# A four-layer gated cross-attention stack on one core: attended rows read ahead of the score maxima, and a quantised FFN whose weights are quantised inside the norm block

## The chip, the cores and the metric

The kernel runs on one core of a Trainium2 chip. The metric is the device time of one execution in microseconds, of which the median of several runs is taken; lower is better. The profiler's record of one further execution gives the durations below. PE is the matrix engine (TensorE), DVE the vector engine, ACT the scalar engine, POOL the GpSimd engine, SP the engine that starts most transfers.

## The reference

Sixteen sequences of 128 tokens by 256 features pass four layers. Each adds a gated attention over a context and then a gated feed-forward network, both of a layer norm of `x`. The two parts touched here belong to the first layer:

```python
# attention: 32 heads of 8 features, rotary positions on q and k
logits = einsum('bqhd,bkhd->bhqk', q, k) / sqrt(8)
attn = einsum('bhqk,bkhd->bqhd', softmax(logits), v).reshape(b, n, 256) @ Wout + bout
x = x + tanh(g_xattn[0]) * attn

# feed-forward: activations per token to 8 bits, weights to -1, 0, 1 times a mean
def act_quant(x):    scale = 127 / clip(max|x|, 1e-5);  return clip(round(x * scale), -128, 127) / scale
def weight_quant(w): scale = 1 / clip(mean|w|, 1e-5);   return clip(round(w * scale), -1, 1) / scale
def bitlinear(x, w): return act_quant(x) @ weight_quant(w).T
h = silu(bitlinear(x, w1)) * bitlinear(x, w3)           # 704 hidden features
x = x + tanh(g_ffn[0]) * bitlinear(h, w2)               # x here is its layer norm
```

## The kernel before, in words

`build` runs a list `program` of stages, each a block with one instruction stream per engine and a barrier behind it. The streams meet through semaphores: each engine takes its instructions in order, and one that waits holds all behind it on that engine. All 16 batches stay in SBUF in `X`.

**`norm_block`** subtracts the mean and scales each batch into `XN` (line 358), and PE turns `XN` 128 columns at a time (line 416), so that ACT can write it transposed to `XNT` (line 426). With `kind="quant"` DVE first takes every token's largest value over all of `XN` (line 382), multiplies by 127 over it and adds the constant `MAGIC`, which rounds (line 388), clips (line 392) and subtracts `MAGIC` (line 393). The transposes wait for line 393, group by group of four batches.

**`small_attention`** with `kind="rope"` is the first layer's attention. Its work on one batch is cut into stages; `OFF` gives each stage an offset in slots, eight slots to a period, one batch a period, so that a period works on stages of several batches. `slot_ops` yields the stages of a slot in the order of the tuple `ORDER`, and each engine writes the stages that it takes part in by that order. Three stages matter here. `score`: PE multiplies two sets of four heads (line 746), DVE takes the maxima (line 997), and PE's next `score` waits for them (`s_max`). `turn_av`, in slots 2 and 3: PE transposes the weighted values of 16 heads each into one bank (line 814). `attended`, in the same slots: DVE divides them by their sums (lines 1039 and 1047), and frees the bank for the second `turn_av`, which waits for it (`o_tok`). In slot 2 both `score` and `attended` stand.

**`quant_block`** is the feed-forward network behind the quantising norm block. DVE sums the absolute weights (line 2244), PE adds over partitions (line 2178), DVE rounds, clips and converts all 4352 columns of weights to `WB` (lines 2254 to 2261), and PE waits for that (`gained`). Then a hardware loop of four turns takes four batches each: POOL copies the turn's activations to `XS` (line 2172), PE makes the first products of a batch (`gate_up`, line 2188, eight matmuls), ACT applies silu (line 2230), DVE multiplies and quantises the hidden row (`hidden`, lines 2266 to 2286), PE turns it (`turn_hidden`, line 2196), ACT copies it (`hidden_out`, line 2225), PE makes the second product (`project_down`, line 2203) and DVE adds it to `X` (`add_out`, line 2291). PE's order in a turn is `gate_up(0)`, then for each batch `gate_up(b + 1)`, `turn_hidden(b)`, `project_down(b)`. Every turn starts with two small DVE products of the scales, for which ACT waits.

Of the kernel before, what the change touches and what calls it, by code (L numbers as in the profile page):

```python
# [15 lines left out]
ALU = mybir.AluOpType  # L16
# [9 lines left out]
P = 128  # L26
# [54 lines left out]
def build(nc, x_in, ctxT_in, ctx_in, pos_in, mrow_in, mcol_in, gates_in, weights, wo_in, modb_in, experts_in, rows_in, rows_out, out):  # L81
    with ExitStack() as ctx:
# [23 lines left out]
        ZERO = sb("ZERO", [P, DIM])  # L106
        LNS, LNA = sb("LNS", [P, GROUP, 6]), sb("LNA", [P, GROUP, 2])
# [26 lines left out]
        quant_step = count("quant_step")  # L134
        modb_loaded = count("modb_loaded")
# [99 lines left out]
        named = dict(ln_var=ln_var, ln_power=ln_power, dve_step=dve_step, act_step=act_step, pool_step=pool_step, rstd_in=rstd_in, rstd_out=rstd_out,  # L235
# [11 lines left out]
        def first_block():  # L247
# [7 lines left out]
            with nc.Block() as block:  # L255
# [11 lines left out]
                def _(pool):  # L267
# [10 lines left out]
                    ch.step(pool.memset(ZERO[:, :], 0.0))  # L278
                    ch.settle()
# [48 lines left out]
        def norm_block(prefetch, kind="plain", tg=None, rows=None, loads=None, stats=False):  # L328
# [8 lines left out]
            XQT = XNT[:, 0, :].bitcast(BF16).rearrange("p (k t) -> p k t", k=KD)  # L337
            with nc.Block() as block:
# [8 lines left out]
                def _(dve):  # L347
# [32 lines left out]
                    if quant:  # L380
                        ch.settle()
# [8 lines left out]
                        for g in range(TURNS):  # L390
                            part = XN[:, g * GROUP:(g + 1) * GROUP, :]
                            ch.link(dve.tensor_scalar(part, part, MAGIC + 127.0, MAGIC - 128.0, ALU.min, ALU.max))
                            dve.tensor_scalar(part, part, MAGIC, None, ALU.subtract).then_inc(xn_ready.sem, 1)
                    ch.close()

                if stats:
                    @block.gpsimd
                    def _(pool):
                        for g in range(TURNS):
                            ln_rstd(pool, ln_var.at(0, g + 1), g * GROUP, GROUP).then_inc(ln_power.sem, 1)  # L400
                elif rms:
# [6 lines left out]
                def _(pe):  # L408
                    for g in range(TURNS):
# [11 lines left out]
                def _(act):  # L421
                    dst = XQT if quant else XNT
                    for g in range(TURNS):
                        for k in range(KD):
                            act.wait_ge(xnT_ps.sem, xnT_ps.at(g, k + 1))
                            act.copy(dst[:, k, g * GT:(g + 1) * GT], PS[2 * (g % 2) + k][:, :]).then_inc(xnT_sb.sem, 1)


        def small_attention(s, tg, NH, HD, kind, MODT=None):
# [49 lines left out]
            with nc.Block() as block:  # L479
# [1653 lines left out]
        def quant_block(s, tg):  # L2133
            begin(TURNS, dve_step=STEPS, act_step=STEPS, copied=1, gu_ps=GROUP, silu_done=GROUP, h_done=GROUP,
                  o_tok=GROUP, pT_ps=GROUP, pT_sb=GROUP, down_ps=GROUP, x_done=GROUP, rstd_in=1)
            begin(1, s_ps=1, s_sub=1, gained=1, p_exp=1)
            NCH = HID0P // P
            WB = tile("WB", [P, WIDTH[s]], BF16)
            XS = tile("XS", [P, KD, GT])
# [4 lines left out]
            XSB = XS[:, 0, :].bitcast(BF16).rearrange("p (k t) -> p k t", k=KD)  # L2144
            SG = tile("SG", [P, 2, HID0])
            H, Y = tile("H", [P, HID0])[:, :], tile("Y", [P, HID0])[:, :]
            HQ, HT = tile("HQ", [P, 2, HID0P], BF16), tile("HT", [P, 2, HID0P], BF16)
# [10 lines left out]
            wsum, wmean, wstep = STAT[:, 0:3], STAT[:, 4:7], STAT[:, 8:11]  # L2158
            cg, cu = STAT[:, 16:16 + GROUP], STAT[:, 24:24 + GROUP]
            hmax, hinv, hout = STAT[:, 32:33], STAT[:, 34:35], STAT[:, 36:38]  # L2160
            parts = (("w1", 0, KD * HID0), ("w3", KD * HID0, 2 * KD * HID0), ("w2", 2 * KD * HID0, WIDTH[s]))
            with nc.Block() as block:
# [5 lines left out]
                @block.gpsimd  # L2168
                def _(pool):
                    with pool.Fori(0, TURNS) as i:  # L2170
                        pool.wait_ge(gu_ps.sem, gu_ps.at(i, 0))
# [817 lines left out]
```

## Time and profile before

| | |
|---|---|
| median of 3 runs | 2657.47 us (2652.13 to 2659.86) |
| the profiled execution | 2646.94 us, span 2645.2 us |
| busy: PE, DVE, ACT, POOL | 2303.1, 1648.5, 1109.7, 693.7 us |
| mean granted clock of PE | 0.923 of full speed |
| first attention (`rope`) | about 28 to 327.5 us |
| quantising norm block | 328.7 to 352.2 us |
| `quant_block` | 352.5 to 480.7 us |

The profile names each instruction by line, engine, operation and tiles. A share of busy time is an average over stages: PE is busy for 15.2 of the 16.4 us of a period in the first attention, and for 63 of the 114 us of the quantised loop. What an edit is worth is read from its own stage.

### The profile page before, as it was taken

What the parts mean: (1) busy time and instruction counts of PE and PEld (TensorE: products, weight loads), DVE (VectorE), ACT (ScalarE), POOL (GpSimd) and SP (SyncE); (2) the same over time, 40 slices, a digit from 0 to 9 for tenths busy, and PEclk for the clock granted to TensorE, in tenths of its full rate; (3) what the DMA queues carried; (4) which work ended last, traced back from release to release, by engine and by line L of the source; (5) the groups of instructions that cost most, each with busy time, mean ns of one, the idle gap of its engine ahead of it and who ended that gap; (6) DMA issues with size and microseconds to landing.
All of it is one profiled execution on the core that took longest, in us unless ns stands there. A gap on an engine that the chain in (4) does not pass through costs nothing. (4 is left out here: it accounts for less than half of the span.)

```text
span 2645.2 us, 46716 instructions
## 1 busy us (share of the span) xinstructions
PE 2303.1 (87%) x16030; PEld 1853.8 (70%) x16031; DVE 1648.5 (62%) x3846; ACT 1109.7 (42%) x2327; POOL 693.7 (26%) x622
## 2 busy tenths in 40 slices
PE   5999835699999499989789999969949996989998
PEld 3666523599999377768779989958837775846667
DVE  5677576666667644456768878856756774522227
ACT  2555513344444155522367777742215662111221
POOL 2000000133232100022345555532145432510014
PEclk7999966799999699999999999989969996989999
DMA  2000030200000100000100000000000004121112
GB/s 84 6 6 4 6 121 0 106 5 9 8 5 1 64 1 1 1 6 1 67 30 5 10 5 1 1 34 1 1 4 6 6 3 168 74 98 46 46 42 82
DMA packets 36585, 77.11 MB, mean 29 GB/s; under 512 B 8801, under 2 KB 29921, under 8 KB 33330
## 3 DMA queue, kind: packets, MB, share of 16 engines
q1 hardware_dynamic: 33330, 66.36, 7.0%
q0 software_dynamic: 3072, 8.39, 0.9%
q8 instruction: 105, 1.72, 0.3%
q14 instruction: 78, 0.64, 0.1%
HBM read 58.22 MB, written 16.52 MB: 28 GB/s over the span
## 5 line engine op out<-in xcount | busy, mean ns | idle before, releaser
L997 DVE TENSOR_REDUCE nmax<-PS 128x4 f32<-128x512 f32 (+1 forms) x320 | 169.1, 578 | 172.4 <-PE PS L746 166.9
L1119 ACT ACTIVATE pT<-PS 128x512 f32<-128x512 f32 x256 | 150.0, 600 | 42.1 <-PE PS L769 40.9
L233 POOL TENSOR_TENSOR LNR<-LNV,MHALF 128x4 f32<-128x4 f32 (+4 forms) x48 | 41.4, 862 | 446.6 <-DVE LNV L227 445.6
L2644 PE MATMUL PS<-EXP_routed,XT_routed 128*128 x312 | 143.3, 603 | 2.3 <-DVE XT_routed L2721 2.3
L2032 ACT ACTIVATE H<-PS 128x512 f32<-128x512 f32 x64 | 38.2, 597 | 231.1 <-PE PS L1963 231.1
L416 PE MATMUL PS<-IDENT,xn 128*128 128x128 f32 x224 | 46.2, 396 | 92.4 <-DVE xn L358 48.8
L790 PE MATMUL PS<-pT,vs 128*32 128x128 f32 (+1 forms) x2048 | 123.9, 286 | 0.5 <-ACT avT L1129 0.4
L1251 POOL TENSOR_TENSOR WREG<-WREG,STAT 128x512 f32<-128x512 f32 x64 | 66.6, 1040 | 217.6 <-DVE STAT L1371 217.6
L614 POOL TENSOR_TENSOR hrstd<-hvar,MHALF 128x16 f32<-128x16 f32 x32 | 92.5, 2908 | 109.5 <-DVE hvar L961 109.5
L1101 ACT CAST qT<-PS 128x512 fp32r<-128x512 f32 x96 | 56.2, 586 | 153.2 <-PE PS L705 153.0
L1963 PE MATMUL PS<-XHI,WHI 128*128 128x512 f32 x256 | 102.3, 400 | 12.1 <-POOL WLO L2041 11.7
L416 PEld LDWEIGHTS PS<-IDENT,xn 128*128 128x128 f32 x224 | 42.8, 214 | 95.3 <-DVE xn L358 51.1
L2086 DVE TENSOR_TENSOR H<-H,PS 128x512 f32<-128x512 f32 x64 | 44.0, 687 | 98.7 <-ACT H L2032 98.2
L2727 DVE TENSOR_TENSOR H_routed<-H_routed,PS 128x512 f32<-128x512 f32 x39 | 26.8, 687 | 124.1 <-PE PS L2644 124.1
L1454 ACT CAST PHI<-PS 128x512 fp32r<-128x512 f32 x64 | 37.6, 587 | 158.5 <-PE PS L1328 158.5
L2644 PEld LDWEIGHTS PS<-EXP_routed,XT_routed 128*128 128x128 f32 x312 | 60.1, 194 | 62.6 <-issue 60.8
L1376 DVE TENSOR_REDUCE STAT<-PS 128x4 f32<-128x512 f32 x64 | 44.0, 687 | 93.3 <-PE PS L1317 93.1
L1963 PE MATMUL PS<-XHI,WLO 128*128 128x512 f32 x256 | 101.8, 398 | 0.0
L1963 PE MATMUL PS<-XLO,WHI 128*128 128x512 f32 x256 | 101.1, 395 | 0.0
L746 PEld LDWEIGHTS PS<-kT,qT 24*128 24x128 f32 (+1 forms) x1024 | 69.9, 194 | 38.3 <-issue 35.2
L1587 POOL TENSOR_TENSOR STAT<-STAT,MHALF 128x4 f32<-128x4 f32 x64 | 64.5, 1007 | 106.5 <-DVE STAT L1718 106.5
L1841 ACT ACTIVATE WREG<-PS,STAT 128x128 f32<-128x128 f32 x256 | 90.8, 374 | 2.5 <-DVE STAT L1751 2.5
(400 smaller groups left out, 7537.3 us busy)
## 6 DMA issues: line engine op xcount, KB each, us to landing
EXP_routed<-experts SPq DMA_DIRECT2D x8, 1536.0 KB, 11.5
WREG<-weights SPq DMA_DIRECT2D x4, 1536.0 KB, 8.1
rows_in<-ZERO SPq DMA_DIRECT2D x1, 4992.0 KB, 16.2
XG_routed<-rows_in SPq DMA_DIRECT2D x39, 128.0 KB, 2.0
rows_out<-Y_routed SPq DMA_DIRECT2D x39, 128.0 KB, 1.7
WREG<-weights SPq DMA_DIRECT2D x2, 2129.0 KB, 10.8
WREG<-weights SPq DMA_DIRECT2D x2, 2048.5 KB, 9.5
WREG<-wo SPq DMA_DIRECT2D x2, 2048.0 KB, 7.6
```

Source lines behind the costliest of these rows:

```text
L416: ins = pe.transpose(PS[2 * (g % 2) + k][:, b * P:(b + 1) * P], XN[:, g * GROUP + b, k * P:(k + 1) * P], IDENT[:, :])
L614: pool.tensor_tensor(hrstd[:, n, :], hvar[:, n, :], MHALF[:, 0:NH], ALU.pow).then_inc(rstd_out.sem, 1)
L746: ins = pe.matmul(PS[n % 2][:, c * P:(c + 1) * P], qT[rows, r, 4 * half + c, :], kT[rows, r, 4 * half + c, :], start=not causal, stop=True ...
L790: ins = pe.matmul(dst, v1[:, r, h, :], pT[:, u % PB, c * P:(c + 1) * P], start=True, stop=True, skip_group_check=True)
L997: ins = dve.tensor_reduce(dst, S[:, :, lo:hi], AX, ALU.max, negate=True)
L1101: act.copy(dst, PS[5][:, :]).then_inc(qkT_sb.sem, 1)
L1119: act.activation(pT[:, u % PB, :], PS[2 + u % 2][:, :], ACT.Exp, scale=float(HD) ** -0.5).then_inc(p_exp.sem, 1)
L1251: pool.tensor_tensor(pr, pr, psums[:, t % 2, :].unsqueeze(2).broadcast_to([P, 4, P]), ALU.mult).then_inc(p_norm.sem, 1)
L1587: pool.tensor_tensor(qrstd[:, t % 2, :], qvar[:, t % 2, :], MHALF[:, 0:4], ALU.pow).then_inc(rstd_out.sem, 1)
L1841: ins = act.activation(PR[:, t % 2, cols], PS[0][:, cols], ACT.Exp, bias=nmax[:, t % 2, c:c + 1], accum_out=psums[:, t % 2, c:c + 1])
L1963: ins = pe.matmul(bank[:, :], gate_or_up(wt, a, which, k, f), xt[:, t % 2, k, :], start=(k == 0 and m == 0 and not (mod and which == 0)), ...
L2644: ins = pe.matmul(bank[:, :], XT[:, c % 3, k, :], EXP[:, bass.ds(off + (which * GU + k * UH), UH)], start=(k == 0), stop=(k == KD - 1))
```

## The change

In the `rope` branch of `small_attention`, `attended` moves in `ORDER` from behind `turn_av` to just behind `turn_max`. The quantised layer becomes one function, `quant_layer`: its norm block now also quantises the weights. ACT sums absolute weights with an accumulating activation, scales and shifts them by `MAGIC`, POOL clips, ACT shifts back into `WB`; POOL also clears `HQ`. The transposed activations are shifted back by ACT while it copies them, in place of DVE's second pass. `quant_block` no longer loops: 16 batches stand in a row, PE reads the activations in place, and `gate_up` runs two batches ahead. A few one-column operations per batch are folded together. Two constants (`SHIFT`) are set in the first block, and `MOD_END` goes from 8 to 7, since the list of stages is one shorter.

```diff
@@ norm_block
                     if quant:
+                        dve.wait_ge(w_mean.sem, w_mean.at(0, 1))
+                        ch.link(dve.tensor_scalar(wmean, PS[7][:, 0:3], 1.0 / (HID0 * DIM), 1e-5, ALU.mult, ALU.max))
+                        dve.reciprocal(wstep, wmean).then_inc(w_step.sem, 1)
                         ch.settle()
                         ch.link(dve.tensor_reduce(aux[:, :], XN[:, :, :], AX, ALU.max, apply_absolute_value=True))
...
                         for g in range(TURNS):
                             part = XN[:, g * GROUP:(g + 1) * GROUP, :]
-                            ch.link(dve.tensor_scalar(part, part, MAGIC + 127.0, MAGIC - 128.0, ALU.min, ALU.max))
-                            dve.tensor_scalar(part, part, MAGIC, None, ALU.subtract).then_inc(xn_ready.sem, 1)
+                            dve.tensor_scalar(part, part, MAGIC + 127.0, MAGIC - 128.0, ALU.min, ALU.max).then_inc(xn_ready.sem, 1)
...
+                        pool.memset(HQ[:, :, :], 0.0)
+                        for n, (raw, _) in enumerate(parts):
+                            pool.wait_ge(w_round.sem, w_round.at(0, n + 1))
+                            pool.tensor_scalar(raw, raw, MAGIC + 1.0, MAGIC - 1.0, ALU.min, ALU.max).then_inc(w_clip.sem, 1)
...
+                        pe.wait_ge(w_abs.sem, w_abs.at(0, 1))
+                        pe.matmul(PS[7][:, 0:3], ONES[:, :], wsum, start=True, stop=True).then_inc(w_mean.sem, 1)
...
+                        act.wait_ge(w_loaded[qs].sem, 32)
+                        for n, (raw, whole) in enumerate(parts):
+                            ins = act.activation(whole, raw, ACT.Abs, accum_out=wsum[:, n:n + 1])
+                        ins.then_inc(w_abs.sem, 1)
+                        act.wait_ge(w_step.sem, w_step.at(0, 1))
+                        for n, (raw, _) in enumerate(parts):
+                            act.activation(raw, raw, ACT.Identity, scale=wstep[:, n:n + 1], bias=SHIFT[:, 0:1]).then_inc(w_round.sem, 1)
+                        for n, (raw, whole) in enumerate(parts):
+                            act.wait_ge(w_clip.sem, w_clip.at(0, n + 1))
+                            act.activation(whole, raw, ACT.Identity, bias=SHIFT[:, 1:2])
@@ small_attention
-                    ORDER = ("turn_max", "score", "score_t", "av", "turn_av", "attended", "copy_x", "add", "pad_max", "turn", "heads",
+                    ORDER = ("turn_max", "attended", "score", "score_t", "av", "turn_av", "copy_x", "add", "pad_max", "turn", "heads",
@@ quant_block
-                    with pool.Fori(0, TURNS) as i:
-                        pool.wait_ge(gu_ps.sem, gu_ps.at(i, 0))
-                        pool.tensor_copy(XSB[:, :, :], XQT[:, :, bass.ds(i * GT, GT)]).then_inc(copied.sem, 1)
...
-                    with pe.Fori(0, TURNS) as i:
-                        pe.wait_ge(copied.sem, copied.at(i, 1))
-                        gate_up(i, 0)
-                        for b in range(GROUP):
-                            if b + 1 < GROUP:
-                                gate_up(i, b + 1)
-                            turn_hidden(i, b)
-                            project_down(i, b)
+                    gate_up(0)
+                    gate_up(1)
+                    for b in range(BATCH):
+                        if b + 2 < BATCH:
+                            gate_up(b + 2)
+                        turn_hidden(b)
+                        project_down(b)
...
-                        ch.link(dve.tensor_scalar(hmax, hmax, 1e-5, None, ALU.max))
-                        ch.step(dve.reciprocal(hinv, hmax))
-
-                        ch.step(dve.tensor_scalar(hout[:, b % 2:b % 2 + 1], hmax, 1.0 / 127.0, wmean[:, 2:3], ALU.mult, ALU.mult))
-                        ch.settle()
-                        ch.step(dve.tensor_scalar(hinv, hinv, 127.0, None, ALU.mult))
-                        ch.step(dve.tensor_scalar(hout[:, b % 2:b % 2 + 1], hout[:, b % 2:b % 2 + 1], TG[:, tg:tg + 1], None, ALU.mult))
-                        ch.settle()
+                        ch.link(dve.tensor_scalar(hmax, hmax, 1e-5, 1.0 / 127.0, ALU.max, ALU.mult))
+                        ch.step(dve.tensor_scalar(hout[:, b % 2:b % 2 + 1], hmax, wgain, None, ALU.mult))
+                        ch.link(dve.reciprocal(hinv, hmax))
```

In the first attention, DVE's rows in the middle of a period read as follows before; `qp` and `kp` are the split queries and keys of a later batch, `nmax` the maxima of `score`, `otok` the attended rows.

```order
L924 CAST kp<-fresh 128x32x8 x2
L927 TENSOR_TENSOR kp<-fresh,kp 128x32x8
L997 TENSOR_REDUCE nmax<-PS 128x4 x2
L1039 RECIPROCAL rsum<-PS 128x16
L1047 TENSOR_TENSOR otok<-PS,rsum 128x128
L1039 RECIPROCAL rsum<-PS 128x16
L1047 TENSOR_TENSOR otok<-PS,rsum 128x128
L997 TENSOR_REDUCE nmax<-PS 128x4 x2
```

The same place of the change:

```order
L958 CAST kp<-fresh 128x32x8 x2
L961 TENSOR_TENSOR kp<-fresh,kp 128x32x8
L1073 RECIPROCAL rsum<-PS 128x16
L1081 TENSOR_TENSOR otok<-PS,rsum 128x128
L1031 TENSOR_REDUCE nmax<-PS 128x4 x2
L1073 RECIPROCAL rsum<-PS 128x16
L1081 TENSOR_TENSOR otok<-PS,rsum 128x128
L1031 TENSOR_REDUCE nmax<-PS 128x4 x2
```

The first division of the period (reciprocal and product) has moved from behind the pair of maxima to ahead of it; the second stands where it stood, and PE's rows are the same in both.

ACT's rows of the quantised layer before, from its norm block to the first silu (`SG`):

```order
L426 CAST XNT<-PS 128x512 x8
L338 UNCONDITIONAL_BRANCH
L2216 UNCONDITIONAL_BRANCH
L2218 UNCONDITIONAL_BRANCH
L2218 ISA
L2228 ISA
L2230 ACT_TABLE_LOAD
L2230 ACTIVATE SG<-PS,STAT 128x512
```

And of the change:

```order
L445 ACTIVATE WB,STAT<-WREG 128x1408 x2
L445 ACTIVATE WB,STAT<-WREG 128x1536
L449 ACTIVATE WREG<-WREG,SHIFT,STAT 128x1408 x2
L449 ACTIVATE WREG<-WREG,SHIFT,STAT 128x1536
L452 ACTIVATE WB<-WREG,SHIFT 128x1408 x2
L452 ACTIVATE WB<-WREG,SHIFT 128x1536
L458 ACTIVATE XNT<-PS,SHIFT 128x512 x8
L346 UNCONDITIONAL_BRANCH
L2244 UNCONDITIONAL_BRANCH
L2258 ACT_TABLE_LOAD
L2258 ACTIVATE SG<-PS,cg 128x512
```

Nine passes over the weights have come in ahead of the eight copies of `XNT`, and no load of a function table stands among them; the one ahead of silu stays.

## Rows read from the trace of the kernel before

**Rows 1.** The page's first row.
```profile
span 2645.2 us, 46716 instructions
```

**Rows 2.** PE's waits, 50 to 328 us: total us, times, longest.
```profile
PE PS L814 <- DVE otok L1047: 14.7, 14, 1.4
```

**Rows 3.** Timeline, one rope period: start us, duration us, instruction [idle before <- releaser].
```profile
134.45 0.43 DVE L927 TENSOR_TENSOR kp<-fresh,kp 128x256 fp32r<-128x256 f32 x1
...
135.03 1.29 DVE L997 TENSOR_REDUCE nmax<-PS 128x4 f32<-128x512 f32 x2
...
136.51 0.29 DVE L1047 TENSOR_TENSOR otok<-PS,rsum 128x128 f32<-128x128 f32 x1
...
136.95 0.63 PE L814 MATMUL PS<-IDENT,avT 128*128 128x128 f32 x4 [0.99 <-DVE otok L1047]
```

**Rows 4.** Stretches: us; busy PE, PEld, DVE, ACT, POOL; clock; DMA; GB/s.
```profile
134.36:150.78 16.42, 15.19 (x179) 10.94 (x175) 12.28 (x39) 9.41 (x18) 1.59 (x3) 1.00 0.02 5
167.28:185.43 18.15, 16.84 (x178) 12.08 (x175) 12.30 (x41) 9.43 (x18) 1.59 (x3) 0.91 0.02 5
```

**Rows 5.** Timeline, the quantised layer's norm block.
```profile
328.71 5.26 DVE L358 TENSOR_SCALAR xn<-X,LNM,LNR 128x256 f32<-128x256 f32 x16 [0.90 <-PEq L479]
...
339.24 4.29 DVE L388 TENSOR_SCALAR xn<-xn,rinv 128x256 f32<-128x256 f32 x16
...
345.04 6.52 PE L416 MATMUL PS<-IDENT,xn 128*128 128x128 f32 x32 [18.68 <-DVE xn L393]
...
350.46 1.77 ACT L426 CAST XNT<-PS 128x512 bf16<-128x512 f32 x3 [0.27 <-PE PS L416]
```

**Rows 6.** Timeline, `quant_block` up to its first product with `w3`.
```profile
352.76 1.04 POOL L2172 COPY XS<-XNT 128x1024 bf16 x1 [24.39 <-POOLq L338]
...
357.41 0.59 PE L2178 MATMUL PS<-STAT,ONES 128*128 128x3 f32 x2 [5.86 <-DVE STAT L2244]
...
366.96 4.68 PE L2188 MATMUL PS<-WB,XS 128*128 128x512 bf16 x16 [8.96 <-DVE WB L2261]
...
370.56 1.07 DVE L2266 SCALAR_TENSOR_TENSOR H<-PS,STAT,SG 128x512 f32<-128x512 f32 x2 [3.56 <-ACT SG L2230]
```

**Rows 7.** Timeline, `quant_block`, the first turn's last two batches.
```profile
383.42 1.36 PE L2188 MATMUL PS<-WB,XS 128*128 128x512 bf16 x8
...
384.95 1.41 POOL L2172 COPY XS<-XNT 128x1024 bf16 x1 [31.15 <-PE PS L2188]
385.50 1.24 DVE L2283 TENSOR_SCALAR Y<-Y 128x704 f32<-128x704 f32 x1
...
387.22 0.48 DVE L2291 SCALAR_TENSOR_TENSOR X<-PS,STAT,X 128x256 f32 x1
...
389.70 0.15 DVE L2274 TENSOR_SCALAR STAT<-STAT 128x1 f32<-128x1 f32 x1
...
390.51 0.59 DVE L2282 TENSOR_SCALAR Y<-H,STAT 128x704 f32<-128x704 f32 x1
...
392.14 0.48 DVE L2291 SCALAR_TENSOR_TENSOR X<-PS,STAT,X 128x256 f32 x1
...
392.28 0.82 PE L2196 MATMUL PS<-IDENTB,HQ 128*128 128x128 bf16 x6 [1.99 <-DVE HQ L2286]
...
394.06 1.46 PE L2203 MATMUL PS<-WB,HT 128*128 128x256 bf16 x6 [0.96 <-ACT HT L2225]
```

**Rows 8.** Timeline, `quant_block`, its last addition to `X`.
```profile
480.23 0.48 DVE L2291 SCALAR_TENSOR_TENSOR X<-PS,STAT,X 128x256 f32 x1 [3.05 <-PE PS L2203]
```

**Rows 9.** POOL by line and form: busy us, mean ns | idle before.
```profile
L614 POOL TENSOR_TENSOR hrstd<-hvar,MHALF 128x16 f32<-128x16 f32 x32 | 92.5, 2908 | 109.5 <-DVE hvar L961 109.5
...
L598 POOL TENSOR_SCALAR WREG<-WREG,TG 128x256 f32<-128x256 f32 x2 | 2.0, 976 | 0.0
```

**Rows 10.** ACT by line and form: busy us, mean ns | idle before.
```profile
L1841 ACT ACTIVATION_READ_ACCUMULATOR WREG<-PS,STAT 128x1 f32 x256 | 54.4, 213 | 0.0
...
L2005 ACT CAST WHI<-WREG 128x1536 fp32r<-128x1536 f32 x8 | 11.8, 1470 | 0.6 <-PEq L479 0.3 <-PEq L338 0.3
```

More of the change, by code:

```diff
@@ L425, in _ @@
                             act.wait_ge(xnT_ps.sem, xnT_ps.at(g, k + 1))
-                            act.copy(dst[:, k, g * GT:(g + 1) * GT], PS[2 * (g % 2) + k][:, :]).then_inc(xnT_sb.sem, 1)
+                            src, mine_ = PS[2 * (g % 2) + k][:, :], slice(g * GT, (g + 1) * GT)
+                            if quant:
+                                act.activation(XQT[:, k, mine_], src, ACT.Identity, bias=SHIFT[:, 1:2]).then_inc(xnT_sb.sem, 1)
+                            else:
+                                act.copy(XNT[:, k, mine_], src).then_inc(xnT_sb.sem, 1)
         def small_attention(s, tg, NH, HD, kind, MODT=None):
@@ L2216, in _ @@
+                    for b in range(BATCH):
[3 more added lines that the diff above has]
+                        project_down(b)
                 @block.scalar
                 def _(act):
-                    with act.Fori(0, TURNS) as i:
-                        act.wait_ge(rstd_in.sem, rstd_in.at(i, 1))
-                        ch = Chain(act, act_step, i)
-                        def hidden_out(b):
-                            act.wait_ge(pT_ps.sem, pT_ps.at(i, b + 1))
-                            act.copy(HT[:, b % 2, :], PSB[6][:, 0:HID0P]).then_inc(pT_sb.sem, 1)
-                        for b in range(GROUP):
-                            act.wait_ge(gu_ps.sem, gu_ps.at(i, b + 1))
-                            for c, (lo, hi) in enumerate(halves):
-                                ins = act.activation(SG[:, b % 2, lo:hi], hidden_bank(b, 0, c), ACT.Silu, scale=cg[:, b:b + 1])
-                                if c == 0:
-                                    ch.step(ins)
-                            ins.then_inc(silu_done.sem, 1)
-                            if b:
-                                hidden_out(b - 1)
-                        hidden_out(GROUP - 1)
-                        ch.close()
@@ new lines, in _, with hidden_out @@
+                    act.wait_ge(rstd_in.sem, rstd_in.at(0, 1))
+                    ch = Chain(act, act_step)
+                    def hidden_out(b):
+                        act.wait_ge(pT_ps.sem, pT_ps.at(0, b + 1))
+                        if b >= 2:
+                            act.wait_ge(down_ps.sem, down_ps.at(0, b - 1))
+                        act.copy(HT[:, b % 2, :], PSB[6][:, 0:HID0P]).then_inc(pT_sb.sem, 1)
+                    for b in range(BATCH):
+                        act.wait_ge(gu_ps.sem, gu_ps.at(0, b + 1))
+                        for c, (lo, hi) in enumerate(halves):
+                            ins = act.activation(SG[:, b % 2, lo:hi], hidden_bank(b, 0, c), ACT.Silu, scale=cg[:, b:b + 1])
+                            if c == 0:
+                                ch.step(ins)
+                        ins.then_inc(silu_done.sem, 1)
+                        if b:
+                            hidden_out(b - 1)
@@ L2841, in modulation @@
             return keep[0]
-        MOD_END = 8
+        MOD_END = 7
         def load_wo(layer):
@@ L2854, in build @@
             lambda: small_attention(0, 0, 32, 8, "rope"),
[L2855 to L2856 removed]
+            lambda: quant_layer(1, 4, 2),
             lambda: norm_block(None, loads=load_wo(0), stats=True),
```

128 lines of the change are left out of this document (59 added, 69 removed).

## The prediction

> **What bounds the kernel now.** I took the page first (for the span), then PE's waits and the timeline of the first attention, then the timeline of the quantised layer. The profiled execution took 2646.94 us, of which 1.7 us lie around the span [rows 1]; the median of the runs is 10.5 us higher, and I carry that over unchanged at the end. A difference under 0.3% (8 us) can't be told from none here.
>
> In the first attention PE is the bound: in a period of 16.4 us it is busy for 15.2 us, DVE for 12.3 us [rows 4]. Its one large wait is that of the second `turn_av` for DVE's attended rows: 14 times, 14.7 us in all [rows 2]. In a period DVE has split the keys at 134.88, starts the two maxima at 135.03, and only then divides; the attended rows are there at 136.80, and PE, which was free at 136.95 - 0.99 = 135.96, goes on at 136.95 [rows 3]. Of these waits 13 stand in the steady stretch and make 13.9 us; the last, 0.77 us, is in the drain, where no maxima stand ahead of it. Most periods last 16.4 or 16.5 us at the full granted clock; five last about 18.1, and in them the granted clock is 0.91 of full [rows 4]. In each of these the matmuls run at the lower level directly after this wait, and at no other place of the steady stretch.
>
> The quantised layer has two bounds, one after the other. DVE runs through the norm block from 328.71 on, and the transposes start at 345.04, behind the first group's second clipping pass; the last copy of ACT ends at 352.23 [rows 5]. Then PE stands idle until DVE has quantised the weights: the first product of `quant_block` begins at 366.96, the first hidden row on DVE at 370.56 [rows 6]. In the loop DVE sets the pace where it can: with no wait of its own, one addition follows the other after 392.14 - 387.22 = 4.92 us [rows 7]. Sixteen of these would be 79 us; from 366.96 to 480.71 it takes 113.75 us [rows 6, 8], because every turn begins with a filling of about 3.6 us and ends with a drain of 3.5 us [rows 8], and `gate_up` of a turn's third batch waits behind the first batch's second product.
>
> **The change, part by part.** *Attended rows first.* The first division takes from 136.23 (the end of the maxima, less the usual overlap of 0.09) to 136.80, 0.57 us [rows 3]. Its bank is ready at about 135.02, when PE's first `turn_av` ends (its start 134.36 opens the stretch in [rows 4], and its four transposes take as long as the second's 0.63 us [rows 3]). So it ends near 135.65, before PE is free at 135.96, and the wait goes. What is late next: the maxima end 0.57 us later, at 136.9; PE's next `score` needs them, and without the wait it gets there after `turn_av` and one projection, at about 138.81 - 0.99 = 137.8. That leaves 0.9 us. In four periods at the loop's branch DVE starts later, and I leave 0.1 us each: 13.9 - 0.4 = 13.5 us. The five slow periods cost 18.15 - 16.42 = 1.73 us more, of which 0.2 is other waiting; with nothing left to stop PE I take them as gone: 5 x 1.5 = 7.5 us. Bounds 0 and 7.5. Together **21.0 us**.
>
> *Weights quantised in the norm block.* ACT begins at about 328.7. A pass over 1536 columns from SBUF takes 1.47 us [rows 10], so one over 1408 about 1.35; three passes are 4.2 us, and three accumulator reads of 0.21 [rows 10] bring the sum to 333.5. PE's small product takes 0.6 [rows 6], DVE's two small operations 0.4: the steps stand at 334.7. DVE, which waits for them in line, would have gone on at 334.0, so its multiplying pass begins at 340.0, not 339.24 [rows 5]. ACT rounds by 336.1, 337.5 and 339.0. POOL's clip of this form is not in the trace. Below, POOL's copy takes 1.04 us for 1024 columns [rows 6], 1.4 us for 1408; above, its multiplication by a gate takes 0.98 us for 256 columns [rows 9], 5.4 us if all of it grows with the columns. I take one start like that row's and the copy's pace beyond: 0.98 + 1152 x 1.02 ns = 2.15 us (2.3 for 1536). The clips end at 338.3, 340.5 and 342.8, and ACT's last passes are over at 344.3, before any transposed activation arrives: nothing of ACT's 13 us of passes is on the path. But POOL and DVE hold each other up. A clipping pass of 704 columns on DVE takes 1.24 us beside POOL's copy, and the same pass of the next batches fits into the 0.6 us steps between their neighbours; the copy itself takes 1.41 against 1.04 alone [rows 6, 7]. I read this as one standing still while the other runs, so DVE's multiplying pass, due at 340.0, gives up the 2.8 us to 342.8. DVE's second pass falls away for the first group: after 4.29 us of multiplying, 0.75 us of clipping in place of the 1.5 before PE's 345.04. The transposes start at 340.0 + 4.29 + 0.75 + 2.8 = 347.85, and by the 7.2 us from first transpose to last copy [rows 5] the block ends at 355.05, 2.8 us later. Bounds: 0.5 us with clips of 1.4 us, 13 us with clips of 5.4 us.
>
> The Trainium skill (GPSIMD Engine Reference, section 8, Key points) says that GpSimd shares its SBUF interfaces with VectorE and contends with instructions in a two-port mode. The trace agrees with its 1.24 us; the rule alone gives no other sum.
>
> *No prelude.* PE starts `gate_up` straight after the barrier, 0.3 us after 355.05, in place of 14.4 us after (352.5 to 366.96): 355.4. The small products of the scales and the table load run beside it as before, so the first hidden row comes 3.6 us later, as before [rows 6]: 359.0. The 4.99 MB of zeros that SP writes have the same place and nobody waits for them there.
>
> *The straight loop.* Between the clamp and the use of the scale four small operations take 390.51 - 389.70 = 0.81 us [rows 7]. Two of the links fall away, and I take 0.50. DVE's cycle becomes 4.92 - 0.31 = 4.61 us. Can PE follow? At the lower clock its cycle is one turning with its copy, 394.06 - 392.28 = 1.78, then the second product, 1.46 [rows 7], and `gate_up`, half of 4.68 [rows 6]: 5.4 to 5.6 us, longer than DVE's. At the full clock `gate_up` alone is 1.36 [rows 7] and the cycle under 4 us. The loop's mean granted level before is not an argument for either: it holds the idle ends of turns. PE is two batches ahead, so one slow cycle in two is absorbed; I allow 2 us. From the first hidden row: 16 x 4.61 - 0.4 (the first has no addition) + 3.5 for the last drain [rows 8] = 76.9 us, with the allowance 78.9. The end is 437.9 in place of 480.71. **42.8 us** for the layer, the norm block's loss included.
>
> The constants, `MOD_END` and POOL's clearing of `HQ` cost nothing: they lie beside DVE's first pass of 5.26 us [rows 5] or in the first block, where POOL waits; uncovered they are under 2 us.
>
> **The sum.** 21.0 + 42.8 = 63.8 us. Profiled: 2646.9 - 63.8 = 2583. Median: 2657.5 - 63.8 = **2593 us**.
>
> **The rivals.**
> 1. *PE becomes the bound in the straight loop* and the granted clock stays at its lower level: about 0.9 us per batch more than DVE's cycle, 14 batches, 13 us, of which 2 are in the sum; if the same low clock also stays in five attention periods, 7.5 more. For it: a wait of 1 us was enough to bring the clock down in 5 of 13 periods. Against it: at the lower level PE would be busy for 4.6 of 5.4 us, and `gate_up` did rise within such stretches before (1.36 for eight behind 4.68 for sixteen). 2604 to 2612.
> 2. *POOL is slower than taken.* Clips of 5.4 us end at 353, DVE waits for them, 10 us more than in the sum: 2603. For it: the only row of the same operation is the dear one. Against it: one input, no pointer scalar.
> 3. *The maxima are now late* and PE waits at `score` in place of `turn_av`: needs more than the 0.9 us left. Then the first part gives between 0 and 7 us: 2607 to 2614.
> 4. *The other side.* POOL's minimum and maximum might run like its power function, 2.91 us for 16 columns [rows 9], 181 ns each. The 4352 columns would take 790 us, with everything behind them: 3390 us. It decides from 64 us for the three clips, 15 ns a column, on.
> 5. *Better:* clips at the copy's pace and no clock loss: 2.3 and 2 us less, 2589. The Trainium skill (GPSIMD Engine Reference, section 3.1, Elementwise — side-by-side cycle accounting) gives about one cycle per element at its 1.2 GHz where little is done to each; an estimate from it is 1.2 us for a clip of 1408 columns, by which the sum would be near this rival's, and no row here shows a clip.
>
> **How the numbers follow.** My forecast, with 5 as its lower part, 0.68, own range 2583 to 2602; rival 1 0.13; rival 2 0.09; rival 3 0.06; rival 4 0.02; not effective at all 0.02. The range of 2582 to 2612 leaves out rival 4, the empty case and the ends of 1 and 3, and below, a median that stands nearer to the profiled time. Faster 0.96, same 0.02, slower 0.02.
>
> **What would show it.** The waits of PE for `otok` fall to about 1 us in total and no period of the attention has a clock under 1. POOL's three clips are 2 to 2.5 us each, and DVE's multiplying pass stretches from 4.3 to about 7 us. The first product of `quant_block` stands within 1 us of the last copy. DVE's cycle is 4.6 us with no wait but at the ends. Wrong it would be if PE is named as releaser of DVE's hidden rows in the loop, if POOL's clips exceed 3 us, or if PE's `score` waits for `nmax`.

## The result

The changed kernel takes 2588.93 us (median of 4 runs, 2581.40 to 2596.41) against 2654.80 (4 runs, 2651.11 to 2659.86) for the kernel before on the same chip: 0.9751 of its time, 95% interval 0.9708 to 0.9794. The prediction was 2593, 2582 to 2612. Measured twice more, unaltered, it took 2593.52 (0.9732, 0.9689 to 0.9776) and 2594.20 us (0.9745, 0.9718 to 0.9772). Its 13 runs fall into two groups, three at 2581 to 2582 and ten at 2592.7 to 2596.4, so that 2588.93, the middle of four, lies where no single run does; all three profiles are of the upper group, and what sets the lower one apart isn't shown.

The profiled execution took 2596.41 us, 50.5 us less than the one of before, where 63.8 had been predicted. The page begins:

```profile
span 2594.7 us, 46449 instructions
...
PE 2296.3 (88%) x16030; PEld 1852.2 (71%) x16031; DVE 1627.4 (63%) x3796; ACT 1118.2 (43%) x2336; POOL 693.6 (27%) x624
```

I set the same PE instruction of both traces side by side. The gain over the kernel before was, in this profile:

| at the end of | gain so far, us | this stage, us |
|---|---|---|
| the steady stretch of the first attention | 22.1 | 22.1 |
| the first attention | 13.8 | -8.3 |
| the quantised layer | 60.2 | 46.4 |
| the first half of the later layers (1500 us of before) | 58.4 | -1.8 |
| a later attention (1540 us of before) | 55.0 | -3.4 |
| the program | 50.5 | -4.5 |

**The attention.** PE's waits, 50 to 312 us (total us, times, longest); of [rows 2] 1.1 us is left, and the maxima are waited for twice, both in the drain:

```profile
PE PS L848 <- DVE otok L1081: 1.1, 2, 0.8
...
PE PS L780 <- DVE nmax L1031: 0.7, 2, 0.4
```

The timeline of a period, as in [rows 3]:

```profile
142.77 0.42 DVE L961 TENSOR_TENSOR kp<-fresh,kp 128x256 fp32r<-128x256 f32 x1
...
143.51 0.26 DVE L1073 RECIPROCAL rsum<-PS 128x16 f32<-128x16 f32 x1 [0.31 <-PE PS L848]
143.80 0.29 DVE L1081 TENSOR_TENSOR otok<-PS,rsum 128x128 f32<-128x128 f32 x1
...
144.01 1.28 DVE L1031 TENSOR_REDUCE nmax<-PS 128x4 f32<-128x512 f32 x2
144.24 0.63 PE L848 MATMUL PS<-IDENT,avT 128*128 128x128 f32 x4
...
146.09 0.66 PE L780 MATMUL PS<-kT,qT 24*128 24x128 f32 x8
```

The attended rows are there at 144.09, and PE's second `turn_av` follows at 144.24 without a wait. The maxima end at 145.29, 0.80 us before the next `score` at 146.09. Now one full period, and a stretch of the drain (columns as in [rows 4]):

```profile
142.68:158.06 15.38, 15.14 (x178) 10.93 (x175) 12.23 (x41) 9.42 (x18) 1.59 (x3) 1.00 0.02 6
285.12:305.60 20.48, 20.39 (x150) 12.63 (x148) 4.47 (x14) 8.98 (x17) 0.55 (x1) 0.50 0.00 1
```

A period is 15.38 us long in place of 16.42 [rows 4] with the same work, and none of the steady stretch has a low clock. But in the drain, the last periods, where no new batch is projected, PE ran at the lower level, 1.2 GHz, for 20.48 us, although it was busy for 20.39 of them. In the trace of before the drain has no low stretch behind the fifth slow period.

**The norm block**, in order of time; it begins at 314.92:

```profile
314.87 1.38 POOL L414 MEMSET HQ<- 128x1536 bf16 x1 [0.29 <-POOLq L513]
...
314.92 6.32 DVE L366 TENSOR_SCALAR xn<-X,LNM,LNR 128x256 f32<-128x256 f32 x16 [0.90 <-PEq L513]
...
319.24 0.59 PE L428 MATMUL PS<-STAT,ONES 128*128 128x3 f32 x2 [6.68 <-ACT WB L445]
321.15 0.16 DVE L390 TENSOR_SCALAR STAT<-PS 128x3 f32<-128x3 f32 x1
...
321.43 4.39 DVE L393 TENSOR_REDUCE aux<-xn 128x16 f32<-128x4096 f32 x1
321.55 4.57 ACT L449 ACTIVATE WREG<-WREG,SHIFT,STAT 128x1408 f32<-128x1408 f32 x3 [2.36 <-DVE STAT L391]
323.20 2.80 POOL L417 TENSOR_SCALAR WREG<-WREG 128x1408 f32<-128x1408 f32 x2 [6.96 <-ACT WREG L449]
...
326.20 1.47 POOL L417 TENSOR_SCALAR WREG<-WREG 128x1536 f32<-128x1536 f32 x1 [0.19 <-ACT WREG L449]
326.44 1.27 DVE L397 TENSOR_SCALAR rinv<-rinv 128x16 f32<-128x16 f32 x1
327.74 4.29 DVE L399 TENSOR_SCALAR xn<-xn,rinv 128x256 f32<-128x256 f32 x16
...
332.81 5.37 PE L436 MATMUL PS<-IDENT,xn 128*128 128x128 f32 x32 [12.99 <-DVE xn L403]
...
335.67 3.80 ACT L458 ACTIVATE XNT<-PS,SHIFT 128x512 bf16<-128x512 f32 x6 [0.17 <-PE PS L436]
```

Compare [rows 5]. The first pass takes 6.32 us in place of 5.26, and begins together with POOL's clearing of `HQ`. POOL's clips take 1.40 and 1.47 us and end at 327.67; the multiplying pass is undisturbed behind them. What the third clip holds up is L397, an operation on 16 columns: 1.27 us in place of 0.17. The transposes begin 17.89 us after the start (16.33 before), the last copy of ACT ends at 339.47, 24.55 after it (23.5 before).

**`quant_block`**, its start, then two batches in the middle, then the end (compare [rows 6], [rows 7] and [rows 8]):

```profile
339.78 2.55 PE L2215 MATMUL PS<-WB,XNT 128*128 128x512 bf16 x16 [1.59 <-PEq L346]
...
341.22 1.28 ACT L2258 ACT_TABLE_LOAD   x1 [1.75 <-PE PS L2215]
...
343.54 1.08 DVE L2277 SCALAR_TENSOR_TENSOR H<-PS,cu,SG 128x512 f32<-128x512 f32 x2 [3.27 <-ACT SG L2258]
...
384.37 0.48 DVE L2296 SCALAR_TENSOR_TENSOR X<-PS,STAT,X 128x256 f32<-128x256 f32 x1
...
386.57 1.36 PE L2215 MATMUL PS<-WB,XNT 128*128 128x512 bf16 x8
...
388.99 0.48 DVE L2296 SCALAR_TENSOR_TENSOR X<-PS,STAT,X 128x256 f32<-128x256 f32 x1
...
391.49 2.55 PE L2215 MATMUL PS<-WB,XNT 128*128 128x512 bf16 x8
...
420.06 0.48 DVE L2296 SCALAR_TENSOR_TENSOR X<-PS,STAT,X 128x256 f32<-128x256 f32 x1 [2.88 <-PE PS L2232]
```

The first product stands 0.31 us behind the last copy. DVE's cycle is 388.99 - 384.37 = 4.62 us, though `gate_up` changes between the two clock levels (1.36 and 2.55 us for the same eight matmuls; in the middle of the loop every third batch has the slow one). DVE waits for no other engine between the first hidden row and the last addition.

**A gap nobody had asked about.** Here PE stands in an untouched function, `normed_attention`:

```profile
1465.37 0.28 PE L1728 MATMUL PS<-NHI,ULO 128*128 128x256 f32 x1
1467.11 0.37 PE L1693 MATMUL PS<-WREG 128*128 128x128 f32 x1 [1.46 <-issue]
1470.04 1.86 PE L1693 MATMUL PS<-WREG 128*128 128x128 f32 x7 [2.56 <-issue]
```

It waits 4.0 us in two pieces for no engine, and the seven matmuls behind the gap run at the lower clock. The trace of before has nothing like it.

### The profile page after: what moved, and what is told of

It is laid out like the page before. It is cut to its first block and busy times, and to the rows that moved or that the text cites. A ratio compares the mean times of both kernels' runs of the same rounds, so it can differ in the third digit from the quotient of the medians.

```text
span 2594.7 us, 46449 instructions
## 1 busy us (share of the span) xinstructions
PE 2296.3 (88%) x16030; PEld 1852.2 (71%) x16031; DVE 1627.4 (63%) x3796; ACT 1118.2 (43%) x2336; POOL 693.6 (27%) x624
## 5 line engine op out<-in xcount | busy, mean ns | idle before, releaser
L803 PEld LDWEIGHTS PS<-qM,kT 26*128 26x128 f32 (+2 forms) x1024 | 69.5, 193 | 34.5 <-issue 34.5
## 6 DMA issues: line engine op xcount, KB each, us to landing
WREG<-weights SPq DMA_DIRECT2D x2, 2048.5 KB, 10.5
```

What stands on the lines that cost most here:

```text
L803: ins = pe.matmul(PS[2 + n % 2][:, c * P:(c + 1) * P], kT[rows, r, 4 * half + c, :], qM[rows, r, 4 * half + c, :], start=not causal, stop= ...
```

## The experiments

Times are medians. The kernel before, measured together with them, took 2660.70 (7 runs, 2651.91 to 2668.83) for the first four, 2659.55 (7 runs, 2651.18 to 2668.07) for the next four, 2663.54 (9 runs, 2647.87 to 2669.17) for the last four. A time with no interval is one execution. "The layer" is from the norm block's first pass to the next block's first operation on DVE, and the attention's gain is how much earlier than before that first pass starts. Seven of the kernels have the same code in the loop and the same steps in the norm block (changed, `quant_only`, `after_again`, `drain_old`, `after_same` and the two shifted ones); their layers took 105.73 to 106.24 us. An edit of the layer is judged by this column, since the whole times scatter by more than most of them are worth.

| kernel | us | of before (95%) | the layer, us | attention's gain, us |
|---|---|---|---|---|
| before (profile) | | | 152.33 | 0 |
| changed (first profile) | 2588.93 | 0.9751 (0.9708 to 0.9794) | 105.94 | 13.8 |
| rope_only | 2634.08 | 0.9886 (0.9843 to 0.9928) | 152.07 | 14.2 |
| quant_only | 2611.99 | 0.9827 (0.9771 to 0.9883) | 106.15 | 1.0 |
| after_again | 2593.52 | 0.9732 (0.9689 to 0.9776) | 105.90 | 13.9 |
| one_ahead | 2602.26 | | 114.61 | 13.1 |
| drain_old | 2584.86 | 0.9708 (0.9672 to 0.9744) | 106.24 | 18.8 |
| pad_silu | 2587.18 | 0.9717 (0.9682 to 0.9753) | 104.23 | 11.5 |
| unfolded | 2591.76 | | 110.98 | 23.5 |
| dve_clips | 2586.73 | | 107.10 | 22.9 |
| best | 2588.08 | 0.9730 (0.9698 to 0.9763) | 104.32 | 18.4 |
| after_same | 2594.20 | 0.9745 (0.9718 to 0.9772) | 105.90 | 14.0 |
| shift60 | 2587.71 | | 105.80 | 13.7 |
| shift140 | 2590.52 | | 105.73 | 14.1 |

### The two parts apart

`rope_only` is the kernel before with this line of the change:

```diff
-ORDER = ("turn_max", "score", "score_t", "av", "turn_av", "attended", "copy_x", ...
+ORDER = ("turn_max", "attended", "score", "score_t", "av", "turn_av", "copy_x", ...
```

> The kernel before with the new order of stages in the first attention alone. Theory A (the wait for the attended rows goes and with it five drops of the clock): PE's wait for otok falls from 14.7 to about 1 us, the steady stretch is about 22 us shorter, and the attention as a whole 14 us (if the clock falls in its drain as in the profile of the change) or 22 us (if it does not). Time about 2633 to 2641. Theory B (the change's gain is the quantised layer's alone; what the order gives is given back by the clock): within 5 us of before.

`quant_only` is the changed kernel with this line undone.

> The change with the old order of stages in the first attention. Theory A: the quantised layer goes from 152.3 us (norm block to the next block) to 106 us, as in the profile of the change, 46 us, and the attention is as before. Time about 2609. Theory B (part of the layer's 46 us comes from the clock state in which the attention leaves PE): the layer takes 110 us or more.

`after_again` is the changed kernel.

> The change, unaltered, profiled once more. Its four times stand in two pairs, 2581 to 2582 and 2596 us. Theory A: the profile of a short run shows the drain of the first attention at full clock (about 8 us less there than in the first profile) and fewer drops in the later layers. Theory B: the drain is at the low clock in every run, since the order of the work makes it so, and the pairs differ elsewhere.

PE's waits, `rope_only` first, then `quant_only` (50 to 328 us):

```profile
PE PS L814 <- DVE otok L1047: 1.1, 2, 0.8
```

```profile
PE PS L848 <- DVE otok L1081: 14.7, 14, 1.4
```

The order alone takes the waits away and gains 22.8 us by the end of the steady stretch, then loses 8.6 to the start of the norm block. In the quantised layer it gains 0.3. `quant_only` gains 46.2 us in that layer, has the five slow periods of before, and its drain ran at the full clock. So the low clock of the drain doesn't come from the quantised layer. By medians the parts are worth 26.6 and 48.7 us, both together 67.2: 8 us less than the sum of the two, within what the runs of either scatter (14 and 26 us).

### The order in the drain

```diff
-for stage, count_ in STAGES:
+order = STAGES
+if kind == "rope" and isinstance(beta, int) and beta >= BATCH + FIRSTP:
+    order = [p for p in STAGES if p[0] != "attended"]
+    order.insert(5, ("attended", TIMES["attended"]))
+for stage, count_ in order:
```

> The change with the old order of stages in the last periods of the first attention (from period 14 on, where no projection follows), the new one before. In all four profiles with the new order the granted clock is low for 20.5 us from about 285 us on, in the drain; in both with the old order it is full there. Theory A (the two waits of 0.3 to 0.4 us for the maxima in the drain, which the new order brings, are what the clock answers to): the clock stays full in the drain, two waits of about 1 us for the attended rows come back, the layer ends 6 us earlier. Theory B (the drop is due to the steady stretch before it, without a pause): the drop stays, and the attention is 1 to 2 us longer than in the change.

The attention ended 5 us earlier than in the changed kernel's first profile, with a short low stretch:

```profile
271.10:277.90 6.80, 6.80 (x46) 4.96 (x44) 1.52 (x3) 3.60 (x7) 0.00 (x0) 0.50 0.01 2
```

But `unfolded` and `dve_clips`, whose attention is that of the changed kernel, word for word, had no low clock in the drain at all. This is `unfolded`, over the instructions that took 20.48 us above:

```profile
283.46:295.91 12.45, 11.88 (x152) 7.71 (x150) 4.46 (x14) 8.91 (x17) 0.55 (x1) 1.00 0.00 1
```

20.48 - 12.45 = 8.0 us is the price of the low clock there. Of the ten profiles with this drain seven paid it (the changed kernel three times, `rope_only`, `one_ahead`, `shift60` and `shift140`), and `pad_silu`, `unfolded` and `dve_clips` didn't. So the order of stages in the drain is not shown to be the cause: the same code of the attention falls on either side, and what decides it stays open. The small gain of `pad_silu`, 11.5 us, has another reason: its clock was low for 51 us from 42.7 us on, while the first periods fill up, against 27 us in the changed kernel.

### How far ahead PE runs

```diff
 gate_up(0)
-gate_up(1)
 for b in range(BATCH):
-    if b + 2 < BATCH:
-        gate_up(b + 2)
+    if b + 1 < BATCH:
+        gate_up(b + 1)
```

> The change with the first products of a batch one batch ahead instead of two, the loop still straight. Theory A (looking two ahead is needed for DVE's pace): the first products stand behind the second product of the batch before, silu ends 0.5 to 1.3 us after DVE is ready, the cycle is 5.1 to 5.9 us in place of 4.62, the layer 7 to 18 us longer. Theory B (straightness alone gives it): cycle 4.6 to 4.7 us.

The layer is 8.7 us longer. DVE now waits for ACT's silu in every other batch, and the distance between hidden rows changes between 4.62 and about 5.7 us:

```profile
370.38 1.07 DVE L2276 SCALAR_TENSOR_TENSOR H<-PS,cu,SG 128x512 f32<-128x512 f32 x2
...
376.12 1.07 DVE L2276 SCALAR_TENSOR_TENSOR H<-PS,cu,SG 128x512 f32<-128x512 f32 x2 [1.04 <-ACT SG L2257]
```

Here every second batch has `gate_up` at the lower clock, and a lead of one batch doesn't cover it. In the changed kernel it is every third, and a lead of two covers it completely; this is the absorption for which the prediction still allowed 2 us. In `unfolded`, which also leads by two, the clock was low for 13.7 us on end, nearly three batches, and DVE waited for nobody there either.

### The folded scales

```diff
-ch.link(dve.tensor_scalar(hmax, hmax, 1e-5, 1.0 / 127.0, ALU.max, ALU.mult))
-ch.step(dve.tensor_scalar(hout..., hmax, wgain, None, ALU.mult))
-ch.link(dve.reciprocal(hinv, hmax))
+ch.link(dve.tensor_scalar(hmax, hmax, 1e-5, None, ALU.max))
+ch.step(dve.reciprocal(hinv, hmax))
+ch.step(dve.tensor_scalar(hout..., hmax, 1.0 / 127.0, wmean[:, 2:3], ALU.mult, ALU.mult))
+ch.settle()
+ch.step(dve.tensor_scalar(hinv, hinv, 127.0, None, ALU.mult))
+ch.step(dve.tensor_scalar(hout..., hout..., TG[:, tg:tg + 1], None, ALU.mult))
+ch.settle()
```

> The change with the one-column operations of a batch as before. Theory A: DVE's cycle is 4.92 to 4.94 us in place of 4.62, the layer 4.8 us longer. Theory B (PE's cycle is near, so DVE's pace is not what counts): under 2 us longer.

The additions of two batches on DVE:

```profile
367.77 0.48 DVE L2300 SCALAR_TENSOR_TENSOR X<-PS,STAT,X 128x256 f32<-128x256 f32 x1
...
372.69 0.48 DVE L2300 SCALAR_TENSOR_TENSOR X<-PS,STAT,X 128x256 f32<-128x256 f32 x1
```

4.92 us, the cycle of before [rows 7], and a layer 5.0 us longer: 16 x 0.30 = 4.8. The fold is worth what it takes off DVE, which bounds the loop.

### Who clips the weights

```diff
 # after DVE's maximum over XN
+for n, (raw, _) in enumerate(parts):
+    dve.wait_ge(w_round.sem, w_round.at(0, n + 1))
+    dve.tensor_scalar(raw, raw, MAGIC + 1.0, MAGIC - 1.0, ALU.min, ALU.max).then_inc(w_clip.sem, 1)
 # POOL, after the memset
-for n, (raw, _) in enumerate(parts):
-    pool.wait_ge(w_round.sem, w_round.at(0, n + 1))
-    pool.tensor_scalar(raw, raw, MAGIC + 1.0, MAGIC - 1.0, ALU.min, ALU.max).then_inc(w_clip.sem, 1)
```

> The change with the three clips of the weights on DVE, behind its maximum over all activations, in place of POOL. Theory A (POOL and DVE exclude each other, but only the last clip met a DVE pass): DVE takes 2.4 us for the clips in line, its operation that stood 1.27 us is 0.17 again, the norm block is 1.2 to 1.8 us longer. Theory B (POOL's clips cost as much as they save): the same to 0.3 us.

```profile
316.79 2.56 DVE L396 TENSOR_SCALAR WREG<-WREG 128x1408 f32<-128x1408 f32 x3
...
319.83 0.17 DVE L400 TENSOR_SCALAR rinv<-rinv 128x16 f32<-128x16 f32 x1
320.04 4.29 DVE L402 TENSOR_SCALAR xn<-xn,rinv 128x256 f32<-128x256 f32 x16
```

On DVE all three clips take 2.56 us, on POOL 4.27, yet POOL's cost the path only the 1.1 us of L397, which is back at 0.17 here. The layer is 1.2 us longer, near the difference 2.6 - 1.1 = 1.5 us: POOL is the better place, by little, with one profile of each.

### The clearing of `HQ` and the table load

```diff
-pool.memset(HQ[:, :, :], 0.0)
+pool.memset(HQ[:, :, HID0:HID0P], 0.0)
 # ACT, start of quant_block
+act.activation(STAT[:, 120:121], SHIFT[:, 1:2], ACT.Silu)
```

> The change with two edits: POOL clears only the 64 padding columns of each half of HQ, and ACT applies silu to one column ahead of its wait for the scales, which puts the table load there. Theory A (POOL's clearing holds up DVE's first pass, the table load stands ahead of the first silu): DVE's first pass takes 5.3 us in place of 6.32, the norm block is shorter by up to 0.9 us (ACT's sums may set it instead), the first hidden row comes 2.4 us after the first product in place of 3.76. Together 1 to 2.2 us. Theory B (both lie beside ACT's and PE's work): no stage moves by over 0.3 us.

```profile
317.17 0.20 POOL L414 MEMSET HQ<- 128x128 bf16 x1 [0.29 <-POOLq L513]
...
317.21 5.26 DVE L366 TENSOR_SCALAR xn<-X,LNM,LNR 128x256 f32<-128x256 f32 x16 [0.90 <-PEq L513]
...
341.63 1.28 ACT L2246 ACT_TABLE_LOAD   x1 [0.27 <-PEq L346]
...
344.15 1.08 DVE L2278 SCALAR_TENSOR_TENSOR H<-PS,cu,SG 128x512 f32<-128x512 f32 x2 [1.99 <-ACT SG L2259]
```

With 128 columns to clear, DVE's first pass is back at 5.26 us: the 1.38 us of POOL's fill had cost it 1.06. The transposes begin 1.06 us earlier after the block's start, but of that only 0.4 us reaches the last copy of ACT (24.15 in place of 24.55): ACT's copies follow each other by 0.85 us while PE is at the lower clock, and that lasts to the sixth of them here and to the third in the changed kernel. The load of silu's table beside PE's first products brings the first hidden row from 3.76 to 2.27 us behind them, but PE's first product stands 0.52 us behind ACT's last copy in place of 0.31. The layer is 1.7 us shorter: 0.4 + 1.5 - 0.2.

### All that helped, together

`best` is the changed kernel with the edits of `pad_silu` and of `drain_old`, `after_same` the changed kernel.

> Three edits on top of the changed kernel: POOL clears only the padding of the hidden row's tile, ACT loads silu's table at the start of the second block of the quantised layer, and the rope attention's drain keeps the old order of stages. The first two took 1.7 us off the quantised layer where they ran alone (105.94 to 104.23), the third left the attention 5 us shorter than in the changed kernel's own profile, but two profiles of other kernels with the new drain had no low clock there either. If both gains are the kernel's, its median is 4 to 6 us under that of the changed kernel in this call; if the drain's part is chance, 1.7 us, and the intervals overlap. The layer is 104.2 us in both.

> The changed kernel once more, nothing altered, beside the combined version: median 2588 to 2594. Whether its attention's drain falls to the low clock is open: of seven earlier profiles with this drain four did. The quantised layer is 105.9 us whatever the attention does.

The layer is 1.6 us shorter, as expected. 2588.08 (5 runs, 2582.58 to 2595.56) stands against 2594.20 (5 runs, 2592.68 to 2594.52): 6 us, but the intervals of the two ratios overlap, so no gain is shown beyond the 1.6 us of the layer.

### The gap on PE

```diff
+for _ in range(60):      # shift140: 140
+    pe.matmul(PS[7][:, 8:9], IDENTB[:, :], IDENTB[:, 0:1], start=True, stop=True)
 pe.wait_ge(w_abs.sem, w_abs.at(0, 1))
```

> Sixty extra one-column matmuls on PE in the quantising norm block, while PE has nothing to do there; they lengthen PE's code ahead of all later stages by 120 instructions. Their result is not used. The changed kernel's profile has a gap of 4.0 us on PE in the normalised attention of a later layer, at 1466 to 1470, that no wait explains; every kernel with the straight loop has it, and those with the old quantised layer do not. If it comes from where PE's code stands in memory, it shrinks, moves to another instruction or goes; if it comes from the work of that stage, it stays at the same instruction with 4.0 us. The quantised layer stays within 0.5 us of 105.9, since the extra matmuls end before ACT's sums of the weights do.

> The same with 140 matmuls, 280 instructions. If the gap comes from where PE's code stands, it stands elsewhere than in the changed kernel and than with sixty; if from the stage's work, it is at the same instruction with 4.0 us. The extra matmuls may run on behind ACT's sums and push the weights' steps, and with them the norm block, up to 5 us later; that price is the experiment's and is taken out when the times are compared.

The place of the gap, in `shift60`:

```profile
1465.21 0.28 PE L1730 MATMUL PS<-NHI,ULO 128*128 128x256 f32 x1
1465.33 1.05 PE L1695 MATMUL PS<-WREG 128*128 128x128 f32 x8
```

The eight matmuls follow at once and at the full clock. Neither shifted kernel has a wait of PE put down to "issue" after 420 us, while every kernel with the straight loop and no shift has this one, of 3.9 to 4.6 us, at the same instruction; `rope_only` and the kernel before have none. The extra matmuls cost nothing: the layer is 105.8 and 105.7 us. `shift60` and `after_same` have the same gain up to 1500 us of before (58.6 and 58.5); forty microseconds later it is 59.0 against 53.5, and at the end 59.2 against 52.4. So the gap depends on where the code stands, not on the work. Between 1500 and 1540 us of before it costs 3.4 us in the changed kernel's first profile and 5.0 in `after_same`: 4.0 and 4.4 of standing still and the low clock behind it, less what is caught up.

The trace also records what is moved on its two instruction queues (packets, MB, share of 16 engines). For `q8` the whole changed kernel, then its stretch from 1455 to 1475 us, then the whole of `shift60`:

```profile
q8 instruction: 116, 1.90, 0.3%
```

```profile
q8 instruction: 4, 0.07, 1.3%
```

```profile
q8 instruction: 107, 1.75, 0.3%
```

`shift60` and `shift140` have one packet of `q8` in the same 20 us, not four. All ten kernels with the gap have 116 in all; the two shifted ones have 107 and 108, `rope_only` and the kernel before 105. These packets hold 16 KB each. Elsewhere in the program at least 138 matmuls and weight loads of PE start between one and the next, with a median near 260. Only at the gap are there 14 to 38, three times running. In all ten PE goes on 1.71 to 1.78 us after the end of one such packet and, for the second piece of the gap, 1.20 to 1.44 us after the end of the next.

What stands ahead of it is the jump back of this stage's hardware loop. In all ten the first crowded packet begins 1.05 to 1.60 us after PE's branch (1463.28 in the changed kernel), and PE stands still from 2.37 us after it. In the four kernels without the gap PE takes the same branch, and no packet of `q8` begins in the 30 us behind it. So PE stands there while instructions are brought in, and the reading is that the beginning of the loop has to be fetched again after the jump or is still held, by where the loop stands in the code. That `q8` serves PE is read from this timing and these counts; no view shows which instructions a packet holds.

The Trainium skill (Advanced Engine Details and Errata, ISA Cache) lists instruction cache lines of 16 KB, 256 instructions; the packets here have that size, 1.90 MB in 116.

## Why the prediction came out as it did

- **Attended rows first**: predicted 13.5 us of waits and 7.5 us of clock, 21.0; measured 22.1 to 22.4 in the changed kernel and 22.8 in `rope_only` by the end of the steady stretch. The wait fell from 14.7 to 1.1 us, no period there has a low clock, and the maxima keep 0.80 us of slack where 0.9 was worked out. Rival 3 shows itself only as 0.7 us in the drain.
- **Not foreseen: the clock in the drain.** I asked only whether the five drops would go. In seven of ten profiles one longer low stretch came in, worth 8.0 us, where PE hardly paused. "With nothing left to stop PE I take them as gone" held for the periods and failed as a statement on the attention.
- **The norm block**: predicted 2.8 us longer, measured 1.0. The step that failed is the size of a POOL clip, taken as 2.15 us: it took 1.40 us for 1408 columns, the copy's pace, without the 0.98 us that I added for a start. (The estimate of 1.2 us that stands beside rival 5 was too low by 0.2.) The mechanism, one standing still while the other runs, is there, but it met a small operation (1.1 us). And "POOL's clearing of `HQ` costs nothing beside DVE's first pass" was wrong: that cover is no cover on the shared path, it took 1.06 us, of which 0.4 came through to the block's end. The Trainium skill (SBUF — State Buffer, Who interferes with whom) says that a `tensor_scalar` of DVE can enter a mode in which it contends with GpSimd, one of the two then blocking for a whole instruction, and that `tensor_reduce` never contends on trn2. The trace agrees: the maximum over `XN` took 4.39 us beside two clips and 4.42 alone in the trace of before, and the `tensor_scalar` on 16 columns 1.27 us in place of 0.17.
- **No prelude**: predicted 0.3 us between blocks and 3.6 us to the first hidden row, measured 0.31 and 3.76.
- **The straight loop**: predicted 4.61 us a cycle, measured 4.62. The 2 us allowance for the clock wasn't used; from the first hidden row to the end of the last addition it took 77.0 us, where 76.9 without and 78.9 with it were predicted. Rival 1 did not occur. `one_ahead` shows that the lead of two batches is what kept it off.
- **The layer**: predicted 42.8 us, measured 46.4, 46.4 and 46.2. Of the 3.6 us more, 1.8 are the norm block and 1.9 the allowance, less 0.1 for the first row.
- **The sum**: profiled, 63.8 + 1.1 (steady stretch) - 8.3 (drain) + 3.6 (layer) - 9.7 (later stages) = 50.5 us, the measured difference. Of the later stages' 9.7, 3.4 stand in the stretch with the gap on PE; the other 6.3 I can't assign. From the end of the layer to the end of the program `shift60`, without the gap, lost 1.0 us, and `after_same`, with it, 8.0. No step of the prediction spoke of stages that the change leaves alone, and that is the step that is missing.
- **Why the median fell inside all the same**: the profiled time was predicted as 2583 and came out as 2596.4, 13.4 us higher. But the profiled execution of before, 2646.94 us, was a low one: of 27 others of that kernel one, at 2647.87, came near it. I carried its 10.5 us below the median over to the changed kernel, whose profiled execution in fact stood 7.5 us above its own median. 50.5 + 10.5 + 7.5 = 68.5 us is the difference of the medians 2657.47 and 2588.93, 4.7 more than the sum. So the median was hit by luck, by two errors that nearly cancel: 13.3 us too much gain in the sum, 18 us too little from what the two profiled executions happened to be.

## What to carry to other kernels

Read each engine's small operations beside a long one of POOL: here a fill and a clip of POOL held up DVE's `tensor_scalar`, and the clips did not hold up its `tensor_reduce`, so try POOL's work beside a reduction. Let the matrix engine run so far ahead that a batch at the lower clock is covered (one in three here), and the clock stops mattering where another engine is the bound. When a change alters the length of a program, look for idle stretches without a releaser in the stages that it doesn't touch, behind the jump back of a loop above all, count the packets of the instruction queues there, and test them by shifting the code.

## What the runs showed of the hardware

- POOL's clamp with two constants took 1.40 us for 1408 float columns and 1.47 for 1536, 1.0 ns a column or less; its fill of 1536 bf16 columns took 1.38 us.
- ACT's accumulating pass over 1408 columns took 1.36 to 1.38 us and its read-out 0.19.
- PE held the lower clock for 20.48 us while it was busy for 20.39 of them, in seven of ten profiles with the same code of the attention and not in the other three. The Trainium skill (TensorE: Matmul & The Clock Gate, What's actually happening) says that activity releases the throttle; in this stretch the granted clock stayed at 0.50 although the profile shows PE busy but for 0.09 us, so here the measurement decides. A busy share doesn't say how much of the array the matmuls use; no run separates the two.
- PE stood for 3.9 to 4.6 us at one instruction of an unchanged stage in all kernels with the straight loop, and not at all once 120 or 280 instructions stood ahead of it. The gap begins 2.37 us after the jump back of the stage's loop in all ten. With it the trace has 116 packets on instruction queue `q8`, four of them within 11 us at the gap (1462.38 to 1473.09 us in the changed kernel), against 107 and 108 with the shift.
